# A gated attention and FP4 feed-forward block: the setup before the first chunk rebuilt, and the later rows normalised on another engine

## The edit

The order of the first loads becomes Wq before x; the two feed-forward weights w_gate and w_up are loaded early from ScalarE's queue, and w_down is loaded over w_gate's raw copy. Maxima over partitions are found by a TensorE transpose, a VectorE reduction, a diagonal and a product with ones; k and v take bounds on their magnitudes from those of the context, the weights and the biases. The bias of v enters as one more product. Scaling and splitting of the weights is divided among ScalarE, VectorE and GpSimd in another way, and the rows of chunk 0 are normalised on VectorE. The block maxima are cut into five reductions: w_gate's two and w_up's first stand before the chunks, the others in chunk 0. No weight unit runs in chunk 0, six run in each of chunks 1 to 4 and five in chunks 5 and 6; the units' scales for chunk 1 are made in chunk 1. The rows of chunks 2 to 7 are normalised on ScalarE, two tiles behind the twelfth exp and two behind the sixteenth.

```diff
-    UNITS_OF = (4, 5, 5, 5, 5, 5, 5, 0)
+    UNITS_OF = (0, 6, 6, 6, 6, 5, 5, 0)
...
+                sp.dma_start(wq_raw, wq.rearrange("(t p) n -> p t n", p=P)).then_inc(s["ld_wq"], 16)
                 sp.dma_start(xc[:], xchunk(x_rows, 0)).then_inc(x_in, 16)
-                sp.dma_start(wq_raw, wq.rearrange("(t p) n -> p t n", p=P)).then_inc(s["ld_wq"], 16)
                 sp.dma_start(wo_raw, wo.rearrange("(t p) n -> p t n", p=P)).then_inc(s["ld_wo"], 16)
                 sp.wait_ge(s["xt_ps"], KT)
                 sp.dma_start(xc[:], xchunk(x_rows, S)).then_inc(x_in, 16)
-                sp.dma_start(gu_raw[:, 0, :, :], w_gate.rearrange("(t p) n -> p t n", p=P)).then_inc(ld_raw[0], 16)
...
-                    if i == 0:
-                        sp.wait_ge(s["wred"], 2)
...
-                sp.dma_start(gu_raw[:, 1, :, :], w_up.rearrange("(t p) n -> p t n", p=P)).then_inc(ld_raw[1], 16)
                 stack_q(0)
+                sp.wait_ge(s["wred_g"], 2)
                 sp.dma_start(dn_raw, w_down.rearrange("(t p) n -> p t n", p=P)).then_inc(ld_raw[2], 16)
-                sp.wait_ge(s["qs_clear"], 1)
...
-                pool.wait_ge(s["mx_ok"], 1)
-                g.partition_all_reduce(mxa[:, 0:3], mx[:, 0:3], P, ABSMAX).then_inc(s["mxa_ok"], 1)
-                pool.wait_ge(s["mx_ok"], 2)
-                pool.wait_ge(s["mxa_ok"], 1)
-                g.partition_all_reduce(mxa[:, 4:6], mx[:, 4:6], P, ABSMAX).then_inc(s["mxa_ok"], 1)
+                pool.wait_ge(s["k_h"], 1)
+                g.tensor_tensor(kl, kf, kh, ALU.subtract).then_inc(s["k_l"], 1)
...
-                        pool.wait_ge(s["wmx_ok"], 1)
-                        g.partition_all_reduce(w_all, w_max, P, ABSMAX).then_inc(s["wall_ok"], 1)
+                        pool.wait_ge(s["wsplit_h"], 4)
+                        g.tensor_tensor(wol[:], wo_raw, woh[:], ALU.subtract).then_inc(s["wsplit_l"], 1)
+                        pool.wait_ge(s["wsplit_l"], 3)
+                        g.memset(qs[1][3 * DK:P, :, :].bitcast(f32), 0.0).then_inc(s["qs_clear"], 1)
+                        pool.wait_ge(s["qs_clear"], 1)
                     if i < last:
-                        pool.wait_ge(s["wn_ok"], i + 1)
+                        if here:
+                            pool.wait_ge(s["wn_ok"], i)
...
+                def maxima_across(n, where, maxima):
+                    pe.wait_ge(s["mx_ok"], n)
+                    w = maxima.shape[1]
+                    nc.tensor.transpose(where[0:w, 0:P], maxima, ident[:]).then_inc(s["mx_t"], 1)
+
+                def maxima_everywhere(n, where, w):
+                    if n == 1:
+                        pe.wait_ge(s["const_step"], 2)
+                    pe.wait_ge(s["md_ok"], n)
+                    mm(where[:, 256:256 + w], ones[0:w, :], mdiag[0:w, 0:w], start=True, stop=True
+                       ).then_inc(s["mx_b"], 1)
+
+                maxima_across(1, bank[0], mx[:, 0:5])
+                maxima_everywhere(1, bank[0], 5)
...
+                        if i == 1:
+                            pe.wait_ge(s["of_ok"], HG)
+                            maxima_across(3, bank[6], w_max)
+                        q_product(i + 1, 0, 12)
+                        if i == 0:
+                            maxima_across(2, bank[5], mx[:, 5:8])
+                        q_product(i + 1, 12, 16)
+                        if i == 0:
+                            maxima_everywhere(2, bank[5], 3)
+                            pe.wait_ge(s["ks_dma"], 16 * 3 * G)
+                        if i == 1:
+                            maxima_everywhere(3, bank[6], 2)
...
-                pe.wait_ge(s["ld_v"], 16)
-                for b in range(B):
-                    for c in range(CT):
-                        m = mm(bank[6 + b][:], ctx_t[:, c, b * LKV:(b + 1) * LKV], wv_raw[:, c, :],
-                               start=c == 0, stop=c == CT - 1)
-                m.then_inc(s["v_ps"], 1)
-                pe.wait_ge(s["kf_ok"], 1)
                 pe.wait_ge(s["wsplit_l"], 1)
                 q_product(0, 0, 24)
                 pe.wait_ge(s["wsplit_l"], 2)
                 q_product(0, 24, 48)
-                pe.wait_ge(s["ks_dma"], 16 * 3 * G)
-                pe.wait_ge(s["vs_ok"], 2)
-                pe.wait_ge(s["wsplit_l"], 3)
+                pe.wait_ge(s["ld_v"], 16)
+                pe.wait_ge(s["ld_s"], 16)
+                pe.wait_ge(s["kf_ok"], 1)
+                for b in range(B):
+                    for c in range(CT):
+                        mm(bank[6 + b][:], ctx_t[:, c, b * LKV:(b + 1) * LKV], wv_raw[:, c, :], start=c == 0, stop=False)
+                    m = mm(bank[6 + b][:], ones[0:1, :], bv_b[0:1, :], start=False, stop=True)
+                m.then_inc(s["v_ps"], 1)
                 for i in range(NCH):
...
+                act.wait_ge(x_in, 16)
+                act.dma_start(gu_raw[:, 0, :, :], w_gate.rearrange("(t p) n -> p t n", p=P)).then_inc(ld_raw[0], 16)
+                act.dma_start(gu_raw[:, 1, :, :], w_up.rearrange("(t p) n -> p t n", p=P)).then_inc(ld_raw[1], 16)
...
-                normalise(0)
-                act.wait_ge(s["bcol_ok"], 2)
-                act.wait_ge(s["k_ps"], 1)
-                for mt in range(KT):
-                    c = a.activation(kf[:, mt, :], bank[mt // 2][:, (mt % 2) * B * LKV:(mt % 2 + 1) * B * LKV],
-                                     ACT.Identity, bias=bk_c[:, mt:mt + 1])
-                c.then_inc(s["kf_ok"], 1)
...
+                act.wait_ge(s["fac_ok"], 1)
+                for c in wq_halves:
+                    a.activation(wqh[:, :, c], wq_raw[:, :, c], ACT.Copy, scale=cwq).then_inc(s["wsplit_h"], 1)
                 x_high(0)
 
-                for n, c in enumerate(wq_halves):
-                    act.wait_ge(s["fac_ok"], n + 1)
-                    a.activation(wqh[:, :, c], wq_raw[:, :, c], ACT.Copy, scale=1.0).then_inc(s["wsplit_h"], 1)
-                act.wait_ge(s["fac_ok"], 3)
-                a.activation(kh, kf, ACT.Copy, scale=1.0).then_inc(s["k_h"], 1)
+                act.wait_ge(s["fac_ok"], 2)
+                act.wait_ge(s["k_ps"], 1)
+                for mt in range(KT):
+                    c = a.activation(kf[:, mt, :], bank[6 + mt // 2][:, (mt % 2) * B * LKV:(mt % 2 + 1) * B * LKV],
+                                     ACT.Identity, bias=bks[:, mt:mt + 1], scale=ck)
+                c.then_inc(s["kf_ok"], 1)
+                act.wait_ge(s["kf_ok"], 1)
+                a.copy(kh, kf).then_inc(s["k_h"], 1)
...
+                            if i == 0 and mt == 1:
+                                act.wait_ge(s["fac_ok"], 3)
+                                for b in range(B):
+                                    a.activation(v[b][:], bank[6 + b][:], ACT.Copy, scale=cv).then_inc(s["vs_ok"], 1)
+                                a.activation(woh[:], wo_raw, ACT.Copy, scale=cwo).then_inc(s["wsplit_h"], 1)
+                                act.wait_ge(s["wsplit_h"], 3)
+                                a.activation(wo_raw, wo_raw, ACT.Copy, scale=cwo).then_inc(s["wsplit_h"], 1)
+                                act.wait_ge(s["tanh_ok"], 1)
+                                act.wait_ge(s["ld_o"], 16)
+                                a.activation(bo_b[:], bo_b[:], ACT.Copy, scale=tg).then_inc(s["bo_ok"], 1)
...
-                    else:
-                        act.wait_ge(s["wred"], 3)
...
-                        if i == 0 and n == 7:
-                            for w in here:
-                                unit_magnitude(i, w)
+                        if i + 2 <= last and n == 11:
+                            normalise(i + 2, 0, 2)
+                        if i + 2 <= last and n == 15:
+                            normalise(i + 2, 2, TC)
...
+                def maxima_diagonal(n, where, w):
+                    dve.wait_ge(s["mx_t"], n)
+                    link(d.tensor_reduce(mcol[0:w, :], where[0:w, 0:P], AX.X, ALU.max))
+                    d.tensor_scalar(mdiag[0:w, 0:w], ident[0:w, 0:w], mcol[0:w, :], None, ALU.mult
+                                    ).then_inc(s["md_ok"], 1)
+
+                def maxima_read(n, where, dst):
+                    dve.wait_ge(s["mx_b"], n)
+                    d.tensor_scalar(dst, where[:, 256:256 + dst.shape[1]], 1e-30, None, ALU.max
+                                    ).then_inc(s["mx_rd"], 1)
+                    dve.wait_ge(s["mx_rd"], n)
...
+                def gate_maxima(t0, t1):
+                    dve.wait_ge(ld_raw[0], 16)
+                    d.tensor_reduce(am_gu[:, t0:t1, 0, :], gu_raw[:, 0, t0:t1, :].rearrange("p t (b e) -> p t b e", e=BLK),
+                                    AX.X, ALU.max, apply_absolute_value=True).then_inc(s["wred_g"], 1)
+
+                def up_maxima(t0, t1):
+                    dve.wait_ge(ld_raw[1], 16)
+                    d.tensor_reduce(am_gu[:, t0:t1, 1, :], gu_raw[:, 1, t0:t1, :].rearrange("p t (b e) -> p t b e", e=BLK),
```

(142 more changed lines are left out.)

136 lines of the change are left out of this document (41 added, 95 removed).

## The program it belongs to

```python
x = x + tanh(g_xattn[0]) * xattn(layernorm(x), ctx, ctx, Wq, bq, Wk, bk, Wv, bv, Wo, bo)   # 16 heads of 32
x = x + tanh(g_ffn[0])   * ffn(layernorm(x), w_gate, w_up, w_down)
# x: (2, 2048, 512) f32; ctx: (2, 128, 256); Wq, Wo: 512x512; Wk, Wv: 256x512; w_gate, w_up: (1408, 512); w_down: (512, 1408)

def fp4_quant_dequant(x):                        # blocks of 16 along the last dim
    scale = max(max(abs(xb), axis=-1) / 6.0, 1e-12)
    return GRID[searchsorted(MID, abs(xb / scale))] * sign(xb) * scale
def fp4_linear(x, w): return einsum('bsk,nk->bsn', fp4_quant_dequant(x), fp4_quant_dequant(w))
def ffn(x, w_gate, w_up, w_down):
    return fp4_linear(silu(fp4_linear(x, w_gate)) * fp4_linear(x, w_up), w_down)
```

## Baseline

| | before |
|---|---|
| time, median of 3 runs | 1154.78 us (1153.94 to 1154.97) |
| profiled execution: its own time | 1151.5 us |
| profiled execution: its span | 1149.7 us |
| granted TensorE clock, mean | 0.961 |
| TensorE (PE) busy | 1049.4 us, 91% |
| VectorE (DVE) busy | 942.9 us, 82% |
| ScalarE (ACT) busy | 448.5 us, 39% |
| GpSimd (POOL) busy | 565.6 us, 49% |

### Its profile

The page is one execution under the profiler, slowest core; times in us unless marked ns, Lnnn a source line. Parts: engine busy times, 40 slices in busy tenths (PEclk is TensorE's granted clock), DMA queues, the critical chain, the costliest instruction groups (busy, mean ns, idle before and its releaser), DMA issues.

```text
span 1149.7 us, 16714 instructions
## 1 busy us (share of the span) xinstructions
PE 1049.4 (91%) x5533; PEld 492.9 (43%) x5533; DVE 942.9 (82%) x1971; ACT 448.5 (39%) x746; POOL 565.6 (49%) x571
## 2 busy tenths in 40 slices
PE   5465899989999698899999999999999999999997
PEld 3131444434434233444444444444444444444443
DVE  3688888888988756799989989988989989989963
ACT  2333565564665452233333333333333333333331
POOL 4223768678569434345354354354454454444432
PEclk8777999999999898999999999999999999999998
DMA  6663557566677580333333333333342343333241
GB/s 230 221 217 94 119 168 180 139 177 153 173 193 163 149 229 8 101 88 87 89 82 75 89 87 70 89 91 71 84 96 71 80 96 75 82 90 81 69 88 44
DMA packets 227787, 131.91 MB, mean 115 GB/s; under 512 B 178840, under 2 KB 193952, under 8 KB 227488
## 3 DMA queue, kind: packets, MB, share of 16 engines
q1 hardware_dynamic: 226880, 130.33, 44.2%
q10 hardware_dynamic: 864, 1.05, 0.3%
HBM read 57.68 MB, written 19.66 MB: 67 GB/s over the span
## 4 chain that ended last, share of the span: by engine, by line
PE 70%; DVE 11%; DMA 5%; POOL 5%; issue 4%; ACT 3%; SPq 2%; ACTq 0%; DVEq 0%; POOLq 0%
PE bank L1470 39%; PE bank L1487 19%; PE bank L578 4%; PE bank L656 2%; DVE nm L932 2%; DVE w_maxima L998 2%; PE bank L642 2%; PE bank L630 1%; PE bank L595 1%; DMA x_after_attention<-xr 1%; POOL ohl L425 1%; DMA xr<-in_x_dram 1%; DVE xc L919 1%; POOL ql L421 1%; SPq L253 1%
## 5 line engine op out<-in xcount | busy, mean ns | idle before, releaser
L1470 PE MATMUL bank<-gate_up,qf 128*128 128x512 f16 (+1 forms) x2304 | 466.1, 364 | 8.1 <-DMA qf<-xhl 4.1
L1470 PEld LDWEIGHTS bank<-gate_up,qf 128*128 128x128 f16 x2304 | 226.4, 98 | 246.3 <-issue 10.2
L1487 PE MATMUL bank<-down_w,h_across 128*128 128x512 f16 x1056 | 235.9, 382 | 4.8 <-DMA h_across<-h_parts 4.8
L1420 POOL TENSOR_TENSOR h<-h,hsn 128x512 f32<-128x512 f32 (+1 forms) x96 | 93.2, 985 | 153.7 <-DVE hsn L1617 153.7
L1487 PEld LDWEIGHTS bank<-down_w,h_across 128*128 128x128 f16 x1056 | 104.0, 99 | 128.4 <-issue 9.0
L1535 ACT ACTIVATE bank<-h 128x512 f32<-128x512 f32 (+1 forms) x96 | 54.3, 566 | 236.5 <-DVE h L1591 236.5
L1428 POOL TENSOR_TENSOR h_parts<-h,h_parts 128x512 f16<-128x512 f32 (+1 forms) x96 | 101.9, 1075 | 0.0
L1572 DVE TENSOR_TENSOR h<-sg,bank 128x512 f32<-128x512 f32 (+1 forms) x96 | 61.0, 636 | 43.3 <-ACT sg L1518 43.3
L1526 ACT CAST h_parts<-h 128x512 f16<-128x512 f32 (+1 forms) x96 | 56.0, 583 | 102.5 <-POOL h L1420 102.5
L1262 POOL TENSOR_TENSOR xc<-xc,xs 128x512 f32<-128x512 f32 x32 | 33.9, 1058 | 114.5 <-DVE xc L1257 114.5
L630 PE MATMUL bank<-woh,ohl 128*128 128x512 f16 x256 | 82.0, 383 | 3.7 <-POOL ohl L425 3.4
(11 more groups left out here) (170 smaller groups left out, 1600.0 us busy)
## 6 DMA issues: line engine op xcount, KB each, us to landing
xc<-in_x_dram SPq DMA_DIRECT2D x8, 1024.0 KB, 5.2
qs<-qh SPq DMA_DIRECT2D x64, 128.0 KB
xr<-in_x_dram SPq DMA_DIRECT2D x8, 1024.0 KB, 5.3
x_after_attention<-xr SPq DMA_DIRECT2D x32, 256.0 KB, 3.1
xc<-x_after_attention SPq DMA_DIRECT2D x32, 256.0 KB, 2.9
yr<-x_after_attention SPq DMA_DIRECT2D x32, 256.0 KB, 2.9
out_dram<-yr SPq DMA_DIRECT2D x32, 256.0 KB, 2.0
qs<-ql SPq DMA_DIRECT2D x32, 128.0 KB
```

The source lines that it names most:

```text
L1420: g.tensor_tensor(blocks(hb[p][:, a:b]), blocks(hb[p][:, a:b]), per_block(hsn[:, a // BLK:b // BLK], WIDE[c] // BLK), ALU.mult).then_inc(s ...
L1470: m = mm(bank[GU_BANKS[c][half]][:, 0:WIDE[c]], xt[:, a, :], w[:, kt, col:col + WIDE[c]], start=n == 0, stop=n == 3 * KT - 1)
L1487: m = mm(bank[7][:], across(ft, h), w[:, ft, :], start=ft == 0 and n == 0, stop=ft == FT - 1 and n == 2)
```

## A guess before measuring

It took a chain of setup steps to bound the first 125 us, with TensorE nearly full from the second chunk; 9 + 6 + 4 + 9 + 4 + 6 - 5 - 2 = 31 us off 1154.8 gave 1124 us, range 1108 to 1141 us.

## Timing with the edit

Change in run time: +0.99%.

| | before | after |
|---|---|---|
| time, median | 1154.36 us (4 runs, 1151.93 to 1154.97) | 1163.80 us (4 runs, 1162.29 to 1168.12) |
| ratio to before | | 1.0099, 95% interval 1.0067 to 1.0131 |
| profiled execution, span | 1149.7 us | 1160.5 us |
| granted TensorE clock, mean | 0.961 | 0.969 |
| TensorE busy | 1049.4 us | 1063.7 us |

A forecast was written before the change was run, and what follows sets the result against it.

The forecast's parts named there:

- The forecast of the beginning: Up to chunk 1: setup waits, block maxima and chunk 0's weight work leave the path, gains of 9 + 6 + 4 + 9 + 4 + 6 us.
- the 5 us for the scales made late in chunk 1: Chunk 1: weight powers and scales of six units stand between score maxima and attention, 5 us added.
- about cancel: Chunks 1 to 4's sixth unit and ScalarE's normalising against VectorE freed of 1.83 us a chunk; 2 us charged in all.
- The rival that came nearest: Six units and ScalarE's normalising delay six chunks by 4 us each, beginning gains only 20 us: 1159 us; slower given 0.03.
- 9 forecast for this wait: Before the first query product: TensorE's 11.03 us wait, with GpSimd reducing maxima over partitions, is removed; 9 us gained.
- 6 for the wait of GpSimd's query halves: Queries' low half: the second GpSimd reduction, which holds up q_low for 6.04 us, goes; 6 us gained.
- 4 for v and Wo: Before chunk 0: the wait on v, wo and the maxima behind that goes; 4 us gained.
- the 9 forecast: Chunk 0's score maxima: of two 5.93 us block maxima ahead, one moves early, half the other stays before the chunk; 9 us gained.
- The tail of chunk 0: Exps no longer wait for the third block maximum, 4 us; weight units and scales leave, normalising leaves VectorE, 6 us.

## Review

### Why the prediction was wrong

The forecast was 1124 us, a gain of 31 us; measured was 1163.8 us, a loss of 9.4 us. The forecast of the beginning held in the main (35.5 us for 38), and so did the 5 us for the scales made late in chunk 1 (4.5 us). What failed is one step: that in chunks 1 to 4 a sixth weight unit and the normalising on ScalarE "about cancel" with what VectorE is freed of, charged at 2 us in all. In the profiled executions they cost 43.7 us in chunks 1 to 5.

**Main cause.** Each weight unit is split into a high half, which ScalarE makes, and a low half, which GpSimd makes from it; so is the attention output. The sixth unit's high half stands in ScalarE's order behind the last query output and all of the attention output's high halves, while GpSimd's order has the sixth unit's low half ahead of the attention output's low halves. GpSimd stood idle for 5.0 us in each of the four chunks that took over six units, and TensorE's output product waited 5.35 us for it; behind that wait the product ran at a granted clock of 0.51 to 0.53, for 6.2 us in one chunk and some 3 us in the others. Moving that one cast beside the fifth unit's brought the kernel from 1163.8 to 1141.5 us, and the wait and the lower clock were gone. Moving GpSimd's low half instead brought only 1154.3 us, because SyncE then held the stores of the row maxima behind the late unit's transpose, and TensorE waited up to 4.4 us for those.

**The account of chunks 1 to 5**, from the spacing of one VectorE operation in the profiled executions. They took 267.4 us after and 219.2 us before, 48.2 us more.

| part | kernels compared | us |
|---|---|---|
| place of the late cast | changed kernel 267.4, with the cast moved 246.3 | 21.1 |
| the sixth unit's own work | cast moved 246.3, five units a chunk with four left out 232.1 | 14.2 |
| late scales of chunk 1 and what else is left | five units 232.1, kernel before with the normalising moved 227.6 | 4.5 |
| rows normalised on ScalarE | kernel before with the normalising moved 227.6, kernel before 219.2 | 8.4 |

Of the 4.5 us, 4.1 us lie in chunk 1 (49.2 against 45.1 us); the chain of waits there shows 3.5 us from the end of the row maxima, 110.96 us, to the first unit, 114.45 us. Together with the beginning, 35.5 us gained, and the part behind chunk 5, 1.9 us gained, this gives the 10.8 us by which the span grew. Each part is the difference of two single executions, and those of the kernel before scatter over 6.5 us, so the smaller ones are rough.

**The normalising.** The prediction said that its delay of the last exps about cancels with the 1.83 us a chunk that VectorE is freed of. It does not: the kernel before with this part alone was 4.0 us slower (1158.0 against 1154.0 us), and the changed kernel without it 4.9 us faster. ScalarE has to wait for row statistics that VectorE and GpSimd finish between the exps, 2.1 us at the longest, and then works 1.5 us ahead of the last four exps. This is a real cost, but under half of the main one.

**The sixth unit priced by its own durations.** The prediction knew two rounding steps of 0.61 us (the second takes 0.70 us in the traces) and some GpSimd work, and set no more for it; it measured 3.5 us a unit in the better place, and 21.1 us more in four chunks for the place that it had. The prediction never asked where in each engine's order the new unit's steps fall. The diff showed only a table of numbers, 5 to 6; the loops that read the table were outside it, and they send unit six down a branch (`mt = 3`) that no unit had used.

**The rival that came nearest.** The prediction named one way to end slower, 1159 us, with a chance of 0.03: six units and the normalising delay each of six chunks by 4 us, and the beginning gains only 20 us. The measured time is near it, but by other numbers: the beginning gained 35.5 us, and chunks 1 to 5 were delayed by 9.6 us each.

**The beginning.** The prediction summed 9 + 6 + 4 + 9 + 4 + 6 = 38 us of gains up to chunk 1; the trace shows chunk 1 starting at 89.92 instead of 125.40 us, 35.5 us. With the rows normalised on VectorE again it started at 83.8 us, and at 86.2 us with the sixth unit's low half moved later as well, so the normalising on ScalarE takes some of the gain already in chunk 0. By stages: the first query product started at 23.94 instead of 36.71 us (12.8 gained, 9 forecast for this wait). The low half of chunk 1's rows started at 42.48 instead of 63.84 us, another 8.6 us (10 forecast: 6 for the wait of GpSimd's query halves, 4 for v and Wo); it would have been more, but the rows of chunk 1 landed only at 34.0 us, beside the weight loads. The end of chunk 0's row maxima, 67.44 instead of 91.94, gives another 3.1 us, less than the 9 forecast: 3.3 and 2.7 us of weight maxima still stand ahead of the first score maximum. The tail of chunk 0 gave 11.0 us, 10 forecast.

One reason there was wrong though its size was right: the 6.04 us in which the queries' low half waited was put down to GpSimd's second reduction over partitions. That reduction took 0.38 us. The first wait, 11.03 us from 25.67 us on, was put down to such a reduction too; it took 0.39 us at 31.52, and VectorE and ScalarE scaled and split Wq behind it. GpSimd's timeline before:

```profile
31.52 0.39 POOL L414 PARTITION_ALL_REDUCE mxa<-mx  x1 [9.32 <-issue]
43.87 0.38 POOL L417 PARTITION_ALL_REDUCE mxa<-mx  x1 [11.96 <-DVE mx L1108]
50.94 2.26 POOL L421 TENSOR_TENSOR ql<-qf,qh 128x512 f16<-128x512 f32 x2 [6.69 <-issue]
...
100.03 0.37 POOL L487 PARTITION_ALL_REDUCE w_powers<-w_powers  x1 [7.36 <-DVE w_powers L1003]
107.31 4.10 POOL L439 TENSOR_TENSOR w_unit<-w_unit,w_recip 128x512 f32<-128x512 f32 x4 [6.91 <-issue]
```

The time lies in the gaps around it. Between two reductions in a row (31.52 and 43.87) GpSimd waited only for its operand, and so it did for 7.36 us ahead of the third; the first after ordinary work has 9.32 us ahead, and the first ordinary operation after one has 6.69 and 6.91 us ahead. The profile names nobody who was waited for; of the 6.91 us, though, some 3 us passed before the units' scales were ready, at 103.46 us. By the Trainium skill, "GPSIMD Engine Reference", section "2.1 Instruction dispatch", the first call to a freshly loaded kernel pays a load of about 6 us that shows as no instruction; the 6.69 and 6.91 us lie near that, the 9.32 us above it. No run here shows what fills these gaps, so that it is such a load stays an inference. What is shown is that the rebuilt kernel, with no such operation, has none of the three gaps.

Not tried: the cast moved and the normalising back on VectorE together, and the scales of chunk 1 made in chunk 0. How much of the 21.1 us is the wait itself and how much the lower clock behind it was not separated.

### What to carry to other kernels

When a change raises a count (a sixth item where there were five), walk the loops of every engine with the new index before pricing the item: the item's place in each in-order queue, and what stands behind it there, can cost more than its own operations; here 21 us against 14. A wait that is mended on the engine where it shows may only move down to the next queue (GpSimd, then SyncE): look for the producer that is late, not the consumer that waits. A gain in the beginning is safe only as far as the work that was pushed out of it has room later.

### What the runs showed of the hardware

GpSimd's `partition_all_reduce` took 0.37 to 0.39 us, but GpSimd stood for 9.32 us ahead of the first one, and for 6.69 and 6.91 us ahead of the first ordinary operation behind one (of the last, some 3 us were a wait for an operand; what filled the rest no run shows). In the rebuilt kernel TensorE's transpose for the same task took 0.27 us, and VectorE's reduction and diagonal 0.28 and 0.22 us.

The granted clock can take back what a shorter order gives. In the changed kernel with the sixth unit's low half moved later and the rows normalised on VectorE again, TensorE sat idle for 3.31 us ahead of chunk 3's query products; the windows from there on (stretch, its length, busy time of TensorE, its weight loads, VectorE, ScalarE and GpSimd with instructions, granted clock, DMA share, GB/s):

```profile
186.50:189.80 3.30, 0.01 (x1) 0.01 (x1) 3.27 (x5) 1.57 (x4) 3.30 (x4) 0.86 0.66 218
189.80:196.10 6.30, 6.30 (x18) 2.28 (x19) 3.39 (x4) 1.40 (x3) 1.46 (x2) 0.53 0.58 136
```

The clock stood at 0.53, close to the lower level of 1.2 GHz, for 6.3 us, and the first 15 products took 6.32 us; behind them it was 1.00. In the changed kernel the idle time at the same place was 0.49 us, the clock stayed at 1.00, the level of 2.4 GHz, and the 15 products took 3.41 us. Normalising on ScalarE shortens just this wait: in the kernel before, moving only the normalising brought TensorE's waits for the low half of the rows from 10.3 us to 4.7 us in six, which pays back a part of what it costs among the exps.
